# Delta stage of a recurrent megakernel: matrix L built from masked row factors, times clamped decay, times products

## The chip, the cores and the metric

The kernel runs on the 8 cores of one Trainium2 chip, as one program. Two cores share each of the four sequences of 512 tokens: each of them does the whole of the first three layers for its sequence, and half of the last. No core waits for another. The metric is the device time of one execution in microseconds (us), taken from the slowest core. The engines are named as in the profile: PE is TensorE's matmul and PEld its weight load, DVE is VectorE, ACT is ScalarE, POOL is GpSimd and SP is SyncE, which here only issues DMAs.

## The reference

Four layers of a small model, each a sequence mixer times the silu of a feed-forward. Only the mixer of layer 1 is touched, a gated delta rule over 512 tokens, with 16 value heads and 8 key heads of width 128:

```python
def step(Sm, inp):
    q_t, k_t, v_t, b_t, a_t = inp
    Sm = Sm * a_t[..., None, None]
    kv = jnp.einsum('bhk,bhkv->bhv', k_t, Sm)
    u = (v_t - kv) * b_t[..., None]
    Sm = Sm + k_t[..., None] * u[:, :, None, :]
    o = jnp.einsum('bhk,bhkv->bhv', q_t, Sm)
    return (Sm, o)
```

The kernel computes it in chunks of 128 tokens. In a chunk, u solves (I + L) u = r, where L[i, j] is, for tokens j < i, the rate beta of token i over its squared key norm, times the decay from j to i, times the product of keys i and j. Elsewhere L is zero.

## The kernel before, in words

The function `delta_rule_and_mlp` works in NG = 4 turns of HG = 4 value heads (KG = 2 key heads), each with CH = 4 chunks. Turn 0 starts near 165 us of the span, turns 1 to 3 near 290, 408 and 527 us. A matrix such as L or A of one chunk is 128 x 512: four heads of 128 x 128. Every engine follows an order written out by hand; nothing is scheduled by the compiler, and the engines meet only at semaphores. `then_inc` counts a semaphore up and `wait_ge` waits for its count. `st.link` on DVE is an increment followed by DVE's own wait for it.

At the start of a turn, DVE's `key_sums` (L1744 to L1754) works out kr2, the inverse squared key norms, then `br2` (L1753), the row factors of L with 16 columns (chunk by head), then `nbg` (L1754). Between and after come `sum_down` (L1622 or L1625, absent in turn 0), which adds the feed-forward's products of the turn before, `build_l(0)`, `build_l(1)`, and `norm(2)`, `norm(3)` (L1765), which need ACT's inverse norms (L1329). ACT needs for these PE's sums of squares (L945).

`build_l(c)` writes L of chunk c in six instructions: two of 128 x 256 (L1559) take the decay A, clamp it from below and multiply by the key products, which lie in PSUM; four of 128 x 128 (L1563) multiply each head by its row factor, a per-partition scalar of br2. Then POOL's `lower(c)` (L1416) sets to zero all that lies on and above the diagonal. Its end is the semaphore `l`.

PE's `inverse(pair, ...)` then inverts I + L for the chunks 2 pair and 2 pair + 1, by blocks that double in size at each of LV = 7 levels. Level 0 transposes L (L897) after a wait for `l`. The higher levels each do on PE two transposes (L905) and products with copies `Lc` of the first columns (L909), on DVE the masked copy W (L1594), on PE the product with W (L919) and on DVE a subtraction (L1607). At level 0 the last two are L1589 and L1601. POOL's `first_columns(pair)` (L1445) makes the copies Lc, 12 for a pair. Other work is laid between the levels: `middle_first` and `beside_first` on PE hold the projections, gates and key products, `beside_first` on DVE holds `build_a(0)` and `build_a(1)` at level 0 (L1572 to L1580), `build_l(2)` at level 1, `build_a(2)` at level 2, `build_l(3)` and `build_a(3)` at level 3.

POOL's queue in a turn is lower(0), lower(1), first_columns(0), upper(0), upper(1), lower(2), upper(2), lower(3), upper(3), decayed_queries, first_columns(1), and then the unpacking of the next turn's feed-forward weights (`finish_unit`, L219 to L229). `upper` (L1422) is the mask of the other matrix, A.

Of the kernel before, what the change touches and what calls it, by code (L numbers as in the profile page):

```python
# [16 lines left out]
P = 128  # L17
# [646 lines left out]
def delta_rule_and_mlp(nc, g, d, following, packed):  # L664
# [22 lines left out]
    with ExitStack() as ctx:  # L687
        sb = lambda n, s, t=F32: ctx.enter_context(nc.sbuf_tensor("dr_" + n, s, t))
        pre = signals(nc, ctx, "dp", "load na z az ez w lz r sp la cum ecum crow part order")
        sig = signals(nc, ctx, "dr", "wq_in wg_in cw_in wo_in proj gproj tap0 conv silu gate sq ss rn norm kt_ps kt vt_ps vt d_ps kk_ps kq_ps e_row g l0 a0 "  # L690
# [39 lines left out]
        for n, width in (("z", NT * 2 * HV), ("az", NT * 2 * HV), ("w", NT * 2 * HV), ("r", NT * 2 * HV), ("lp", NT * HV), ("la", NG * NC),  # L730
# [22 lines left out]
               "vt_ps": CH, "vt": CH, "d_ps": CH, "kk_ps": CH, "kq_ps": 2, "e_row": CH, "g": CH, "l0": CH, "a0": CH, "dcol": CH, "l": CH, "a": CH,  # L753
# [4 lines left out]
        def counts(turn):  # L758

            return lambda name, n: turn * PER[name] + n  # L760
# [34 lines left out]
        with nc.Block() as block:  # L795
# [30 lines left out]
            def _(pe):  # L826
# [21 lines left out]
                for gi in range(NG):  # L848
# [274 lines left out]
                    pe.wait_ge(sig["l0"], at("l0", 2))  # L1123
# [282 lines left out]
            def _(pool):  # L1406
# [3 lines left out]
                for gi in range(NG):  # L1410
                    at = counts(gi)

                    def lower(c):

                        pool.wait_ge(sig["l0"], at("l0", c + 1))
                        pool.affine_select(out=L[:, c], in_=L[:, c], compare_op=ALU.is_ge, fill=0.0, base=-1,  # L1416
                                           pattern=[[0, HG], [-1, P]], channel_multiplier=1).then_inc(sig["l"], 1)
# [31 lines left out]
                    lower(0)  # L1449
                    lower(1)  # L1450
                    first_columns(0)
                    upper(0)
                    upper(1)
                    lower(2)
                    upper(2)
                    lower(3)
                    upper(3)
# [11 lines left out]
            def _(dve):  # L1469
# [65 lines left out]
                for gi in range(NG):  # L1535
# [16 lines left out]
                    def build_l(c):  # L1552

                        dve.wait_ge(sig["e_row"], at("e_row", c + 1))
                        dve.wait_ge(sig["kk_ps"], at("kk_ps", c + 1))
                        kk = ps[GRAM[c]][:, 0:KG * P].rearrange("p (k n) -> p k n", k=KG)
                        for k in range(KG):
                            hh = slice(2 * k, 2 * k + 2)
                            last = dve.scalar_tensor_tensor(out=L[:, c, hh, :], in0=A[:, c, hh, :], scalar=LEAST, in1=bc(kk[:, k, :], 1, 2),  # L1559
                                                            op0=ALU.max, op1=ALU.mult)  # L1560
                        st.link(last)
                        for h in range(HG):
                            last = dve.tensor_scalar(L[:, c, h, :], L[:, c, h, :], br2[:, c * HG + h:c * HG + h + 1], None, ALU.mult)  # L1563
                        last.then_inc(sig["l0"], 1)
# [175 lines left out]
                    def key_sums():  # L1740

                        for n in range(2):
                            dve.wait_ge(sig["ksq"], at("ksq", n + 1))
                            ins = dve.tensor_reduce(kss[:, n * HG:(n + 1) * HG], (R, kd)[n][:], AX_X, ALU.add)  # L1744
                            if n == 0:
                                st.mark(ins)
                            else:
                                ins.then_inc(sig["kss"], 1)
                        dve.wait_ge(sig["kss"], at("kss", 1))
                        st.wait()  # L1750
                        st.link(dve.tensor_scalar(kr2[:], kss[:], 1e-6, None, ALU.add))
                        st.link(dve.reciprocal(kr2[:], kr2[:]))
                        st.link(dve.tensor_tensor(of_key(br2[:]), of_key(be), bc(kr2[:], 2, 2), ALU.mult))  # L1753
                        st.mark(dve.tensor_tensor(of_key(nbg[:, gi, :]), of_key(nbg[:, gi, :]), bc(kr2[:], 2, 2), ALU.mult))  # L1754
# [1043 lines left out]
```

## Time and profile before

| | us |
|---|---|
| median of three runs | 901.95 |
| the three runs | 901.95, 900.35, 987.65 |
| the profiled execution | 900.38 |
| its span on the slowest core (core 5) | 898.6 |
| spans of the eight cores | 893.4 to 898.6 |

| engine | busy us | share of the span | instructions |
|---|---|---|---|
| PE | 779.5 | 87% | 4067 |
| DVE | 635.7 | 71% | 1449 |
| ACT | 477.3 | 53% | 962 |
| POOL | 283.2 | 32% | 354 |

The span runs from the first to the last instruction on the core, and 1.8 us of the profiled execution's time lie outside it. All durations that are used come from that one execution on core 5. A timeline gives for each group of like instructions its start, the time it covers, and in brackets how long its engine stood idle before it and on what.

### The profile page before, as it was taken

The page shows a single profiled execution, that of the slowest core. Times are in us where ns is not written, and L with a number is a line of the kernel's source. Part 1 is how long each engine was busy: PE and PEld are TensorE (multiplying, and loading weights), DVE is VectorE, ACT ScalarE, POOL GpSimd, SP SyncE. Part 2 cuts the span into 40 slices and gives each one's busy share as a digit, 9 for nine tenths or more (in the row PEclk, how much of TensorE's full clock was granted, in tenths as well). Part 3 has the DMA queues.
Part 4 walks back from the last instruction along what each step waited for, and adds up shares of the span by engine and source line. Part 5 has one row for each costly group of instructions (what it writes and reads, how often), then busy time and mean ns, then how long its engine had stood idle before and what let it go on. Part 6 is the DMA issues. An engine that isn't in the chain of part 4 may idle for free. (4 is left out here: it accounts for less than half of the span.)

```text
span 898.6 us, 12443 instructions; the slowest of 8 cores (893.4 to 898.6 us)
## 1 busy us (share of the span) xinstructions
PE 779.5 (87%) x4067; PEld 585.2 (65%) x4067; DVE 635.7 (71%) x1449; ACT 477.3 (53%) x962; POOL 283.2 (32%) x354
## 2 busy tenths in 40 slices
PE   4589966588899988999979999899588999899998
PEld 2244424455896757967669767699465887667777
DVE  5999986976567967778767688655436666668862
ACT  4666614774467755577655686433333333355552
POOL 1165410739366463564536535400110000000000
PEclk9889996699999999999999999999888999799999
DMA  7000004003110003000030040000098400300000
GB/s 199 23 1 0 1 0 124 1 1 89 31 24 24 1 0 120 24 1 24 0 119 24 1 104 1 1 1 1 29 355 265 153 1 1 106 0 1 1 1 12
DMA packets 17439, 41.99 MB, mean 47 GB/s; under 512 B 7392, under 2 KB 8960, under 8 KB 15328
## 3 DMA queue, kind: packets, MB, share of 16 engines
q1 hardware_dynamic: 15712, 30.86, 12.1%
q0 software_dynamic: 1664, 10.34, 3.3%
q8 instruction: 33, 0.54, 0.2%
q14 instruction: 30, 0.25, 0.1%
HBM read 36.67 MB, written 0.26 MB: 41 GB/s over the span
## 5 line engine op out<-in xcount | busy, mean ns | idle before, releaser
L1545 DVE SCALAR_TENSOR_TENSOR dr_qkv<-bank,dr_cw,dr_qkv 128x511 f32<-128x511 f32 (+2 forms) x96 | 71.4, 747 | 7.6 <-ACT dr_qkv L1198 5.0
L1275 ACT ACTIVATE dr_X<-bank 128x256 f32<-128x256 f32 x96 | 36.0, 385 | 68.5 <-PE bank L905 68.4
L919 PEld LDWEIGHTS bank<-dr_W,dr_X 128*128 128x128 f32 x384 | 49.5, 194 | 25.1 <-DVE dr_W L1594 19.2
L854 PE MATMUL bank<-xn_fm,dr_wq 128*128 128x512 f32 x128 | 63.0, 621 | 0.0
L919 PE MATMUL bank<-dr_W,dr_X 128*128 128x128 f32 x384 | 53.0, 282 | 10.3 <-DVE dr_W L1594 10.3
L508 POOL TENSOR_TENSOR ma_dbx<-ma_u,ma_b_row 128x512 f32<-128x512 f32 x32 | 43.1, 1352 | 53.6 <-DVE ma_h L610 34.7
L1445 POOL COPY dr_Lc<-dr_L 128x256 f32<-128x256 f32 x96 | 53.9, 611 | 0.0
L1919 PE MATMUL bank<-e_part,e_w 128*128 128x512 f32 (+1 forms) x200 | 52.8, 407 | 0.6 <-DVE shared L2112 0.6
L610 DVE TENSOR_TENSOR_SCAN ma_h<-ma_da,ma_dbx 128x512 f32<-128x512 f32 x32 | 45.7, 1428 | 1.5 <-POOL ma_dbx L508 0.4
L327 PE MATMUL bank<-ma_hc,ident 128*128 128x512 f32 x64 | 35.5, 640 | 11.7 <-DVE ma_hc L575 11.6
L1919 PEld LDWEIGHTS bank<-e_part,e_w 128*128 128x128 f32 (+1 forms) x200 | 36.9, 193 | 8.9 <-DVE shared L2112 1.2
L1594 DVE TENSOR_TENSOR dr_W<-bank,dr_same 128x256 f32<-128x256 f32 x96 | 37.4, 416 | 6.3 <-PE bank L909 5.6
L2007 ACT ACTIVATE e_hp<-shared 128x512 fp32r<-128x512 f32 (+1 forms) x25 | 15.8, 632 | 47.6 <-DVE shared L2112 47.6
L1607 DVE TENSOR_TENSOR dr_Yb<-dr_Ya,bank 128x256 f32<-128x256 f32 x48 | 20.2, 422 | 29.1 <-PE bank L919 28.6
L865 PE MATMUL bank<-xn_fm,dr_wg 128*128 128x512 f32 x64 | 30.9, 606 | 8.1 <-ACT dr_gt L1233 8.1
L1071 PE MATMUL bank<-dr_wo,dr_o 128*128 128x256 f32 x128 | 31.1, 385 | 7.3 <-DVE s_mix L1706 3.1
L2366 POOL MEMSET mla_wv<- 128x512 f32 x1 | 0.5, 524 | 115.3 <-POOLq L49 115.3
L854 PEld LDWEIGHTS bank<-xn_fm,dr_wq 128*128 128x128 f32 x128 | 23.6, 199 | 20.1 <-issue 19.8
L2109 DVE TENSOR_TENSOR shared<-shared,bank 128x512 f32<-128x512 f32 (+1 forms) x25 | 17.2, 687 | 24.6 <-PE bank L1919 23.4
L1416 POOL TENSOR_SCALAR_AFFINE_SELECT dr_L<-dr_L 128x512 f32<-128x512 f32 x16 | 10.6, 663 | 72.7 <-DVE dr_L L1563 72.7
L1945 PE MATMUL bank<-e_w,e_hp 128*128 128x256 f32 (+1 forms) x200 | 32.2, 306 | 1.0 <-DVE e_hp L2061 1.0
L957 PE MATMUL bank<-xn_fm,nv_wgt 128*128 128x256 f32 x128 | 32.9, 380 | 0.0
(402 smaller groups left out, 2202.6 us busy)
## 6 DMA issues: line engine op xcount, KB each, us to landing
e_w<-in_e_w POOLq DMA_DIRECT2D x4, 1328.0 KB, 20.1
dr_wq<-in_dr_wq SPq DMA_DIRECT2D x4, 1024.0 KB, 6.1
e_w<-in_e_w POOLq DMA_DIRECT2D x1, 2560.0 KB, 28.3
e_w<-in_e_w SPq DMA_DIRECT2D x1, 2048.0 KB, 11.0
dr_wg<-in_dr_wg SPq DMA_DIRECT2D x4, 512.0 KB, 7.8
dr_wo<-in_dr_wo SPq DMA_DIRECT2D x4, 512.0 KB, 3.8
mla_wo<-in_mla_wo SPq DMA_DIRECT2D x1, 2048.0 KB, 12.4
mla_wqn<-in_mla_wqn SPq DMA_DIRECT2D x1, 1536.0 KB, 8.9
```

What stands on the lines that cost most here:

```text
L327: pe.matmul(y_ps[k][:], ident[:], hc[:, i % 4, :], start=(n == 0), stop=(n == NS - 1)).then_inc(sig["y_used"], 1)
L508: pool.tensor_tensor(dbx[:, i % 4, :], u[:, k, :], b_row[:, n % 3, :], ALU.mult).then_inc(sig["dbx"], 1)
L610: dve.tensor_tensor_scan(h[:, i % 2, :], da[:, i % DA, :], dbx[:, i % 4, :], 0.0, ALU.mult, ALU.add).then_inc(sig["h"], 1)
L854: last = pe.matmul(ps[TILE[i]][:], wq[:, k, i * P:(i + 1) * P], xn_fm[:, k, :], start=(k == 0), stop=(k == K2 - 1))
L919: last = pe.matmul(ps[WB[j]][:, HW + q * P:HW + (q + 1) * P], X[:, j, q, :], W[:, j, of_pair(q)], start=True, stop=True)
L957: last = pe.matmul(ps[MLP][:, n * HS:(n + 1) * HS], w_[:, gi % 2, k, f * P:(f + 1) * P], xn_fm[:, k, z_ * HS:(z_ + 1) * HS], start=(k == 0 ...
L1275: act.activation(X[:, j].rearrange("p q n -> p (q n)"), ps[XB[j]][:, 0:HW], ACT.Copy).then_inc(sig["xt"], 1)
L1445: pool.tensor_copy(Lc[:, j, s - 1, :].rearrange("p (h n b) -> p h n b", h=HG, n=1 << s), L[:, c].rearrange("p h (b two n) -> p h two n b", ...
L1545: ins = dve.scalar_tensor_tensor(out=qkv[:, i, n:], in0=ps[TILE[i]][:, 0:S - n], scalar=cw[:, i, 3 - n:4 - n], in1=qkv[:, i, n:], op0=ALU. ...
L1594: dve.tensor_tensor(blocks(W[:, j]), blocks(ps[WB[j]][:, 0:HW]), bc(same[s - 1][:], 2, 1 << s), ALU.mult).then_inc(sig["w"], 1)
L1919: last = pe.matmul(ps[2 * (u % 2) + n][0:rows(u), :], l, r, start=(i == 0), stop=(i == len(terms) - 1))
L1945: last = pe.matmul(half_bank(4, t), part_, w2[0:rows(u), u, :], start=(u == 0 and t % 2 == 0 and n == 0), stop=(u == NU - 1 and n == 1), s ...
```

## The change

The mask moves from the end of L's construction to its start. POOL no longer masks the finished L. It reads the row factors of chunk c from br2, repeated over 128 columns, masks them, and writes them to L. DVE multiplies that by the clamped decay in one instruction of 128 x 512, and then by the key products in two of 128 x 256. The per-head products with a row factor are gone. DVE's last product is now what the semaphore `l` counts; POOL's select counts `lm`, and a semaphore `br2` tells POOL that the row factors are there. Before it writes L of a turn, POOL waits for the transposes of the turn before.

POOL's order in a turn is now lower(0) to lower(3), first_columns(0), upper(0) to upper(3), and the rest as it was. PE's wait ahead of the first inverse asks for the finished L of two chunks where it asked for the L that was not yet masked.

```diff
@@ PE
-                    pe.wait_ge(sig["l0"], at("l0", 2))
+                    pe.wait_ge(sig["l"], at("l", 2))
                     inverse(0, middle_first, beside_first)
@@ POOL
                     def lower(c):
-                        pool.wait_ge(sig["l0"], at("l0", c + 1))
-                        pool.affine_select(out=L[:, c], in_=L[:, c], compare_op=ALU.is_ge, fill=0.0, base=-1,
-                                           pattern=[[0, HG], [-1, P]], channel_multiplier=1).then_inc(sig["l"], 1)
+                        pool.wait_ge(sig["br2"], at("br2", 1))
+                        if gi:
+                            pool.wait_ge(sig["w_ps"], counts(gi - 1)("w_ps", (c // 2) * NQ + c % 2 + 1))
+                        pool.affine_select(out=L[:, c], in_=bc(br2[:, c * HG:(c + 1) * HG], 2, P), compare_op=ALU.is_ge, fill=0.0, base=-1,
+                                           pattern=[[0, HG], [-1, P]], channel_multiplier=1).then_inc(sig["lm"], 1)
...
-                    lower(0)
-                    lower(1)
+                    for c in range(CH):
+                        lower(c)
                     first_columns(0)
-                    upper(0)
-                    upper(1)
-                    lower(2)
-                    upper(2)
-                    lower(3)
-                    upper(3)
+                    for c in range(CH):
+                        upper(c)
@@ DVE
-                    def build_l(c):
-                        dve.wait_ge(sig["e_row"], at("e_row", c + 1))
-                        dve.wait_ge(sig["kk_ps"], at("kk_ps", c + 1))
-                        kk = ps[GRAM[c]][:, 0:KG * P].rearrange("p (k n) -> p k n", k=KG)
-                        for k in range(KG):
-                            hh = slice(2 * k, 2 * k + 2)
-                            last = dve.scalar_tensor_tensor(out=L[:, c, hh, :], in0=A[:, c, hh, :], scalar=LEAST, in1=bc(kk[:, k, :], 1, 2),
-                                                            op0=ALU.max, op1=ALU.mult)
-                        st.link(last)
-                        for h in range(HG):
-                            last = dve.tensor_scalar(L[:, c, h, :], L[:, c, h, :], br2[:, c * HG + h:c * HG + h + 1], None, ALU.mult)
-                        last.then_inc(sig["l0"], 1)
+                    def build_l(c, steps=(0, 1)):
+                        if 0 in steps:
+                            dve.wait_ge(sig["e_row"], at("e_row", c + 1))
+                            dve.wait_ge(sig["lm"], at("lm", c + 1))
+                            st.link(dve.scalar_tensor_tensor(out=flat(L[:, c]), in0=flat(A[:, c]), scalar=LEAST, in1=flat(L[:, c]),
+                                                             op0=ALU.max, op1=ALU.mult))
+                        if 1 in steps:
+                            dve.wait_ge(sig["kk_ps"], at("kk_ps", c + 1))
+                            kk = ps[GRAM[c]][:, 0:KG * P].rearrange("p (k n) -> p k n", k=KG)
+                            for k in range(KG):
+                                hh = slice(2 * k, 2 * k + 2)
+                                last = dve.tensor_tensor(L[:, c, hh, :], L[:, c, hh, :], bc(kk[:, k, :], 1, 2), ALU.mult)
+                            last.then_inc(sig["l"], 1)
@@ DVE, key_sums
-                        st.link(dve.tensor_tensor(of_key(br2[:]), of_key(be), bc(kr2[:], 2, 2), ALU.mult))
+                        dve.tensor_tensor(of_key(br2[:]), of_key(be), bc(kr2[:], 2, 2), ALU.mult).then_inc(sig["br2"], 1)
+                        dve.wait_ge(sig["br2"], at("br2", 1))
```

The tables of semaphores and of their counts per turn lose `l0` and gain `br2` (1) and `lm` (4).

## Rows read from the trace of the kernel before

**Rows 1.** The page: busy times, group of L1416

```profile
PE 779.5 (87%) x4067; PEld 585.2 (65%) x4067; DVE 635.7 (71%) x1449; ACT 477.3 (53%) x962; POOL 283.2 (32%) x354
...
L1416 POOL TENSOR_SCALAR_AFFINE_SELECT dr_L<-dr_L 128x512 f32<-128x512 f32 x16 | 10.6, 663 | 72.7 <-DVE dr_L L1563 72.7
```

**Rows 2.** L1563 over the run (min/median/max ns)

```profile
L1563 DVE TENSOR_SCALAR dr_L<-dr_L,dr_br x64: 279/281/289, 171.1 to 556.8; 128x128 f32<-128x128 f32 x64
```

**Rows 3.** Timeline of DVE, turn 1: start us, us, what, [idle before <-releaser]

```profile
295.64 0.18 DVE L1753 TENSOR_TENSOR dr_br<-dr_be_all,dr_kr 128x16 f32<-128x16 f32 x1
295.85 0.17 DVE L1754 TENSOR_TENSOR dr_nbg<-dr_nbg,dr_kr 128x16 f32<-128x16 f32 x1
295.94 0.42 DVE L1622 COPY nv_acc<-bank 128x256 f32<-128x256 f32 x1
296.28 0.74 DVE L1559 SCALAR_TENSOR_TENSOR dr_L<-dr_A,bank 128x256 f32<-128x256 f32 x2
297.06 0.88 DVE L1563 TENSOR_SCALAR dr_L<-dr_L,dr_br 128x128 f32<-128x128 f32 x4
...
298.96 0.88 DVE L1563 TENSOR_SCALAR dr_L<-dr_L,dr_br 128x128 f32<-128x128 f32 x4
299.75 0.42 DVE L1622 COPY nv_acc<-bank 128x256 f32<-128x256 f32 x1
300.31 1.28 DVE L1765 TENSOR_TENSOR dr_qkv<-dr_qkv,bank 128x512 f32<-128x512 f32 x2
```

**Rows 4.** Timeline of PE, turn 1, same columns

```profile
297.86 1.02 PE L945 MATMUL bank<-dr_sq,ones 128*128 128x512 f32 x2
299.89 1.36 PE L897 MATMUL bank<-ident,dr_L 128*128 128x128 f32 x8 [1.01 <-DVE dr_L L1563]
...
307.93 1.09 PE L919 MATMUL bank<-dr_W,dr_X 128*128 128x128 f32 x8
...
311.59 0.66 PE L919 MATMUL bank<-dr_W,dr_X 128*128 128x128 f32 x4
```

**Rows 5.** Timeline of POOL, turn 1

```profile
298.01 0.63 POOL L1416 TENSOR_SCALAR_AFFINE_SELECT dr_L<-dr_L 128x512 f32<-128x512 f32 x1 [10.37 <-DVE dr_L L1563]
...
300.49 7.25 POOL L1445 COPY dr_Lc<-dr_L 128x256 f32<-128x256 f32 x12
```

**Rows 6.** Timeline of PE, turn 1, the transposes of the second pair

```profile
337.88 1.07 PE L897 MATMUL bank<-ident,dr_L 128*128 128x128 f32 x8 [0.16 <-DVE dr_Y L1607]
```

**Rows 7.** Timeline of ACT, turn 1

```profile
299.62 1.24 ACT L1329 ACTIVATE bank<-bank,dr_qb 128x512 f32<-128x512 f32 x2
```

**Rows 8.** Timeline of DVE, turn 1, level 1 of the inverse

```profile
307.40 0.74 DVE L1594 TENSOR_TENSOR dr_W<-bank,dr_same 128x256 f32<-128x256 f32 x2
...
310.97 0.75 DVE L1594 TENSOR_TENSOR dr_W<-bank,dr_same 128x256 f32<-128x256 f32 x2
```

**Rows 9.** Timeline of DVE, turn 0

```profile
175.02 1.28 DVE L1765 TENSOR_TENSOR dr_qkv<-dr_qkv,bank 128x512 f32<-128x512 f32 x2 [1.37 <-ACT bank L1329]
...
187.18 0.75 DVE L1559 SCALAR_TENSOR_TENSOR dr_L<-dr_A,bank 128x256 f32<-128x256 f32 x2 [1.72 <-ACT dr_A L1247]
...
189.43 0.75 DVE L1594 TENSOR_TENSOR dr_W<-bank,dr_same 128x256 f32<-128x256 f32 x2
```

**Rows 10.** Timeline of PE, turn 0

```profile
189.90 1.16 PE L919 MATMUL bank<-dr_W,dr_X 128*128 128x128 f32 x8 [0.98 <-DVE dr_W L1594]
```

**Rows 11.** L1601, first in 302.6 to 303.6 us, then in 340.9 to 342 us

```profile
L1601 DVE TENSOR_TENSOR dr_Ya<-ident,dr_W x2: 615/783/951, 302.2 to 302.7; 128x256 f32<-128x256 f32 x2
L1601 DVE TENSOR_TENSOR dr_Ya<-ident,dr_W x2: 620/620/621, 341.0 to 341.5; 128x256 f32<-128x256 f32 x2
```

**Rows 12.** L1445 in 302.0 to 303.5 us

```profile
L1445 POOL COPY dr_Lc<-dr_L x3: 651/906/1007, 301.7 to 303.2; 128x256 f32<-128x256 f32 x3
```

**Rows 13.** L1660, two SBUF inputs of 128x512, over the run

```profile
L1660 DVE TENSOR_TENSOR dr_kd<-dr_ktok,dr_dcol x12: 681/858/1711, 233.2 to 619.7; 128x512 f32<-128x512 f32 x12
```

**Rows 14.** L508, a two-input product of POOL, over the run

```profile
L508 POOL TENSOR_TENSOR ma_dbx<-ma_u,ma_b_row x32: 1254/1272/2187, 36.6 to 118.1; 128x512 f32<-128x512 f32 x32
```

More of the change, by code:

```diff
@@ L689, in delta_rule_and_mlp @@
         pre = signals(nc, ctx, "dp", "load na z az ez w lz r sp la cum ecum crow part order")
-        sig = signals(nc, ctx, "dr", "wq_in wg_in cw_in wo_in proj gproj tap0 conv silu gate sq ss rn norm kt_ps kt vt_ps vt d_ps kk_ps kq_ps e_row g l0 a0 "
+        sig = signals(nc, ctx, "dr", "wq_in wg_in cw_in wo_in proj gproj tap0 conv silu gate sq ss rn norm kt_ps kt vt_ps vt d_ps kk_ps kq_ps e_row g br2 lm a0 "
                                      "dcol l a qg ksq kss rk lc w_ps w dy_ps xt_ps xt xy kept ks r u_ps u qs o_ps o1 osq oss orn o3 kd dst s y_ps y order porder")
@@ L752, in delta_rule_and_mlp @@
         PER = {"proj": CT, "gproj": HG, "tap0": CT, "conv": CT, "silu": CT, "gate": HG, "sq": KG, "ss": KG, "rn": KG, "norm": KG, "kt_ps": 2, "kt": 2, "ksq": 2, "kss": 1, "rk": 1,
-               "vt_ps": CH, "vt": CH, "d_ps": CH, "kk_ps": CH, "kq_ps": 2, "e_row": CH, "g": CH, "l0": CH, "a0": CH, "dcol": CH, "l": CH, "a": CH,
+               "vt_ps": CH, "vt": CH, "d_ps": CH, "kk_ps": CH, "kq_ps": 2, "e_row": CH, "g": CH, "br2": 1, "lm": CH, "a0": CH, "dcol": CH, "l": CH, "a": CH,
                "qg": CH, "lc": 2 * NX, "kept": 2 * NQ, "w_ps": 2 * NQ, "w": 2 * NQ, "dy_ps": 2 * NX, "xt_ps": 2 * NX, "xt": 2 * NX, "xy": 2 * NQ, "ks": CH, "r": CH,
```

## The prediction

> **What bounds the kernel now.** The page comes first. PE is busy for 87% of the span and the other engines for less, and POOL's select on L stands there with 72.7 us of idle time ahead of it, all of it waiting for DVE [rows 1]. That idle time belongs to an engine that is 32% busy and is worth nothing by itself. The reader should see in that row only where the hop is: the select is 0.63 to 0.66 us long and lies between DVE's last product on L and PE's transposes of L.
>
> The timelines of turn 1 say what the hop costs. Turns 2 and 3 repeat it within 0.02 us, 118.5 and 236.9 us later, so it counts three times. DVE ends the row factors at 295.64 + 0.18 = 295.82, writes `nbg`, adds a product of the feed-forward, builds L of chunk 0 from 296.28 to 297.94 and L of chunk 1 up to 298.96 + 0.88 = 299.84, then adds a second product, and starts the norms at 300.31 [rows 3]. PE has done its last sum of squares at 298.88, stands for 1.01 us and transposes L from 299.89 to 301.25; eight transposes take 1.07 where nothing holds them, so the second four waited for the second select, which, 0.07 us behind DVE's end and 0.63 long, ends near 300.54 [rows 4 to 6]. DVE's norms do not wait for L. They wait for ACT's first inverse norm, halfway through a pair that starts at 299.62, near 300.24 [rows 7]. From 300.31 on DVE is without a gap up to the copies W of level 1, which start at 307.40, the first being ready near 307.81 [rows 8]. PE's product with the first W starts at 307.93, and there it had not stood idle either [rows 4]. So two chains arrive there nearly together: PE's, which hangs on the finished L, and DVE's, which hangs on the inverse norms and on its own queue. At level 2 the first W is ready near 311.38 and PE comes at 311.59 [rows 4, 8]: DVE has 0.2 us to spare.
>
> Turn 0 differs. DVE stands for 1.37 us ahead of the norms, waiting for ACT. Later build_l(2) waits for a decay of ACT's until 187.18, W of level 2 follows at 189.43, and PE stood for 0.98 us on it [rows 9, 10].
>
> **The change, part by part.**
>
> *Removed from the path: POOL's hop.* PE's second four transposes no longer wait for a select. If L of chunk 1 came at the old 299.84, PE would do all eight in 1.07 us and be done at 300.96, 0.3 us earlier. That alone moves the product with W by at most the distance between PE's start, 307.93, and the first W, 307.81, less one semaphore's 0.07 us: 0.05 us.
>
> *DVE's instructions for one chunk.* Before: a pair of 0.74 us, a gap of 0.04, four products that take 0.88 to their end, 281 ns each; 296.28 to 297.94 is 1.66 us [rows 2, 3]. After: one instruction of 128x512, for which the shortest row of that size with two SBUF inputs gives 0.68 us [rows 13]; the link's 0.04; two products with PSUM, which I cost like the two of before, 0.74. The sum is 1.46 us, 0.20 less for a chunk. Sixteen chunks make 3.2 us of DVE time, nearly all of it off the path, as follows.
>
> *DVE's new wait, ahead of build_l(0).* POOL can start when br2 is there: 295.82 plus the 0.07 us that POOL needed after DVE's end at 297.94 [rows 3, 5], so at 295.89. With 0.63 us for the select the mask is there at 296.52, and DVE starts at 296.59 instead of 296.28: +0.31 us. Behind that waiting instruction stand, on DVE, both chunks of L, two sums, the norms, W of level 0 and the queue up to W of level 1. The copy ahead of it covers 296 to 296.3 and nothing else covers it. That the select now reads a column repeated 128 times is a form no row shows. The bounds are 0.63 us, the select that reads L, and 1.27 us, a POOL product with two full inputs [rows 14]; it has one input as the select of before, so I take 0.63.
>
> *DVE's new instruction beside POOL.* All four selects now run in a row, from 295.89 to about 298.3, and then the copies, while DVE runs an instruction whose two inputs, A and L, both lie in SBUF. Before, L's first product had one input in SBUF and one in PSUM, and POOL was idle beside it. The nearest rows: L1601, also with two SBUF inputs, takes 620 ns beside an idle POOL, and beside POOL's copies one of two took 615 and the other 951; the copies went from 651 to 1007 ns [rows 11, 12]. L1660, of the same size as the new instruction, has 681 ns at best, 858 in the middle and 1711 at worst [rows 13]. The price is 0 below and 1.03 above, which was beside POOL's long products; beside operations of 0.6 us such as these I take 0.33, the second L1601. The Trainium skill (SBUF — State Buffer, section "Who interferes with whom") says that a DVE instruction with two SBUF inputs contends with a GpSimd instruction that reads SBUF, and that the one that comes first holds the shared pair for its whole length. The rows agree with a stall but not always with a full one; what the full one makes is a rival below.
>
> *The sum for turns 1 to 3.* L(0): starts 0.31 late, +0.33 of contention, 0.20 shorter: done at 298.38 instead of 297.94, +0.44. The second chunk starts as much later, and a copy or a last select of POOL stands beside it: +0.33 - 0.20, so L(1) comes at 300.41 instead of 299.84, +0.57. Between L(1) and the norms stands one copy; what follows a copy starts 0.34 us after it, so before, the norms could have started at 299.75 + 0.34 = 300.09, and 0.2 us of their 300.31 was waiting for ACT [rows 3]. Now the copy starts 0.57 later and the norms at 300.66, 0.35 late. DVE's chain then brings the first W 0.35 later, to 308.16, and PE's product starts at 308.23 instead of 307.93: +0.3 us. PE's own chain gives nearly the same: transposes from 300.46 to 301.53 instead of 301.25, +0.28. Level 2's 0.2 us saved in build_l(2) meets DVE's spare time there and gives nothing, and build_l(3) likewise. Three turns: +0.9 us.
>
> *Turn 0.* Nothing waits for L ahead of the norms: DVE's 1.37 us of slack hides the +0.6. At level 2 build_l(2) lies on the path, between ACT's decay and W, and POOL stands idle: -0.2 us, the whole saving.
>
> *POOL's moved selects.* lower(2) and lower(3) go ahead of the 12 copies and cost those 1.2 us, but the 12 take 7.25 us from 300.49 on and serve six levels, of which only the first is under way at 307.93 [rows 4, 5]; at 0.6 us each they stay ahead. At 295.89 POOL has been idle for 8.2 us (10.37 us before 298.01 [rows 5]), so its queue delays none of the selects. upper(0) follows the copies as before. The waits for the transposes of the turn before are long satisfied. No DMA and no step of SP moves.
>
> The total is 0.9 - 0.2 = +0.7 us on the profiled execution's 900.38. That execution and the two close runs shown, 900.35 and 901.95, have a mean of 900.9 (the third, 987.65, stands far apart), and the shown median is the upper of them; from 900.9 the forecast is **901.6 us**.
>
> **The rivals.**
>
> *Faster, by the time that PE gains.* If the contention is nil and the moved selects take POOL's copies out of the way of DVE's instructions between 300 and 307 us, DVE gives up some of what L1601 lost there (0.33 us) and PE's 0.3 comes through: -0.3 us in three turns and -0.2, so 900.9 - 1.1 = 899.8 us. For it speaks the first L1601, which lost nothing. Against it: the copies after the first must still wait for L(1), so they lie where they lay.
>
> *Slower, the full lock.* It sits at DVE's `nbg` and at both new instructions. `nbg` has two SBUF inputs too, and if POOL's first select comes ahead of it DVE stands 0.6 us; then each new instruction waits for a whole select or copy, 0.6 us. This is 0.6 + 0.31 + 0.6 + 0.6 - 0.4 = 1.7 us on L(1), 1.4 to 1.5 on the norms after their slack, 4.3 us in three turns: 900.9 + 4.3 - 0.2 = 905.0 us. It decides from the point where the norms' slack of 0.2 us is used up. The middle of L1660, 0.18 us over its best, speaks against it [rows 13]. It is the rule of the Trainium skill's page on the SBUF, taken at its word.
>
> *Slower still, the repeated column.* At 1.27 us for each select the first mask comes 0.6 later, and the four selects last until 301, so the first new instruction finds a longer one in its way: some +2.4 us in three turns, 908 us. Only the bound speaks for it.
>
> *The change does not shorten the wait.* This is in the forecast: PE waits as long as before, because DVE now waits for POOL ahead of its work where POOL waited behind it.
>
> **How the numbers follow.** Forecast 0.55, PE's gain 0.17, full lock 0.2, slow select 0.05, none of these 0.03. The range reaches from the first rival, less 0.6 us, what the lower of the runs shown lies under their mean, to the full lock: 899.2 to 905.0; outside stand the slow select, the rest and the tails. About 2%, 18 us, is what a measurement of this kernel can tell from no change, and no case reaches it: faster 0.02, within 0.95, slower 0.03.
>
> **What would show it.** In turn 1: the new 128x512 instruction starting 0.7 to 0.8 us after the row factors and lasting near 1.0 us in turns 1 to 3 and 0.68 at chunks 2 and 3; selects of 0.63 us; PE's first transposes in one block of 1.07 us, after 1.0 to 1.7 us of idle time; the norms at 4.8 us after the row factors' end instead of 4.5; the product with W at 12.4 instead of 12.1. It is wrong if the norms still start on ACT's inverse norms, if the selects last over 0.8 us, or if a later level changes by more than 0.2 us.

## The result, and the profile after

The changed kernel takes 902.72 us (median of 20 runs), the kernel before 900.69 (20 runs). The ratio is 1.0021, 95% interval 1.0012 to 1.0030: 1.9 us more, between 1.1 and 2.7. Timed a second time, on another occasion, it gave 1.0041, interval 1.0013 to 1.0068. Both comparisons leave out runs in which one die ran at a lower clock, which the medians hold, so the ratio is not exactly theirs. The forecast was 901.6 us, +0.7 us, with a range that holds the time. But the whole interval of the difference lies above that 0.7, and the 1.9 is 2.7 times what the sum said.

From the page of the changed kernel, its head line, the busy times and the group of the copies Lc:

```profile
span 900.8 us, 12423 instructions; the slowest of 8 cores (895.6 to 900.8 us)
...
PE 779.7 (87%) x4067; PEld 585.7 (65%) x4067; DVE 635.0 (70%) x1401; ACT 477.5 (53%) x962; POOL 284.4 (32%) x354
...
L1448 POOL COPY dr_Lc<-dr_L 128x256 f32<-128x256 f32 x96 | 53.8, 612 | 4.5 <-DVE dr_L L1563 4.5
```

DVE has 48 instructions less and 0.7 us less busy time than the table of before shows, where 3.2 us were to go: most of the rest came back as time that DVE stood inside its instructions, as the next rows show. The copies Lc now show idle time of POOL ahead of them, waiting for DVE's last product on L. The select, which stood in [rows 1] with 72.7 us of idle time, is gone from the page's groups.

This is the new instruction of 128x512 over core 5 (min/median/max ns):

```profile
L1556 DVE SCALAR_TENSOR_TENSOR dr_L<-dr_A,dr_L x16: 684/806/1174, 174.0 to 555.0; 128x512 f32<-128x512 f32 x16
```

It takes 684 ns where nothing is beside it, as forecast from [rows 13], and up to 1174. Turn 1 on the same core, DVE first (start us, us, what, [idle before <-releaser]); it answers to [rows 3, 8]:

```profile
294.65 0.17 DVE L1753 TENSOR_TENSOR dr_br<-dr_be_all,dr_kr 128x16 f32<-128x16 f32 x1
...
295.64 1.02 DVE L1556 SCALAR_TENSOR_TENSOR dr_L<-dr_A,dr_L 128x512 f32<-128x512 f32 x1 [0.27 <-POOL dr_L L1419]
296.69 0.75 DVE L1563 TENSOR_TENSOR dr_L<-dr_L,bank 128x256 f32<-128x256 f32 x2
...
297.70 1.17 DVE L1556 SCALAR_TENSOR_TENSOR dr_L<-dr_A,dr_L 128x512 f32<-128x512 f32 x1
298.90 0.75 DVE L1563 TENSOR_TENSOR dr_L<-dr_L,bank 128x256 f32<-128x256 f32 x2
...
299.91 1.27 DVE L1766 TENSOR_TENSOR dr_qkv<-dr_qkv,bank 128x512 f32<-128x512 f32 x2
...
306.89 0.74 DVE L1594 TENSOR_TENSOR dr_W<-bank,dr_same 128x256 f32<-128x256 f32 x2
```

POOL, which answers to [rows 5]:

```profile
294.90 2.85 POOL L1419 TENSOR_SCALAR_AFFINE_SELECT dr_L<-dr_br 128x512 f32<-128x512 f32 x4 [8.25 <-DVE dr_br L1753]
297.69 0.62 POOL L1448 COPY dr_Lc<-dr_L 128x256 f32<-128x256 f32 x1
299.72 6.39 POOL L1448 COPY dr_Lc<-dr_L 128x256 f32<-128x256 f32 x11 [1.40 <-DVE dr_L L1563]
```

And PE, which answers to [rows 4]:

```profile
299.71 1.09 PE L897 MATMUL bank<-ident,dr_L 128*128 128x128 f32 x8 [1.82 <-DVE dr_L L1563]
...
305.71 1.94 PE L854 MATMUL bank<-xn_fm,dr_wq 128*128 128x512 f32 x4
307.48 0.61 PE L919 MATMUL bank<-dr_W,dr_X 128*128 128x128 f32 x4
```

The row factors' instruction starts at 294.65, and from that moment all times below are counted, since what lies ahead of the stage differs by up to some microseconds from run to run. The first new instruction comes at 0.99 us, when POOL's first select is done. POOL's second select is then under way. The first select of 0.63 us started at 294.90 and the second follows 0.59 behind it, so it ends near 296.12; DVE's instruction ends at 296.66, 0.54 later. The hold goes both ways: the third select, which starts while DVE's instruction is under way, takes 1.08 us.

```profile
296.07 1.08 POOL L1419 TENSOR_SCALAR_AFFINE_SELECT dr_L<-dr_br 128x512 f32<-128x512 f32 x1
```

So the fourth ends only at 297.74. The second new instruction starts at 297.70. POOL's first copy Lc had started at 297.69 and ends near 298.32; DVE's instruction ends at 298.87, 0.55 later. L of chunk 1 is ready at 299.65, 5.00 us after the start of the row factors, where before it was 4.20. PE has stood for 1.82 us by then, does the eight transposes in one block of 1.09 us, and comes to the product with W with no further idle time at 307.48: 12.83 against 12.29 in [rows 3, 4].

For every kernel below the same marks were read on all eight cores; the table gives the medians over the cores, us after the start of the row factors' instruction. In turns 1 to 3 the medians agree within about 0.02 us between turns unless the table says otherwise. Single cores lie within a few hundredths, but for the races told under E1, for turn 2 of E3, where the W product comes between 12.36 and 12.57, and for E4, whose turn 2 reaches 12.30 on one core; turn 0 scatters more. "L(1)" is the end of DVE's last product on L of chunk 1, "W product" the start of PE's L919 at level 1.

| kernel | L(1) | norms | transposes | W product, turns 1 to 3 | W product, turn 0 | W product of level 5, turn 0 |
|---|---|---|---|---|---|---|
| before | 4.19 | 4.67 | 4.25 | 12.28 | 13.50 | 37.42 |
| changed | 5.00 | 5.26 | 5.06 | 12.83 | 13.27 | 37.21 |
| E1, first copy held | 4.52 | 4.77 | 4.57 | 12.34 | 13.66 | 37.62 |
| E2, no meeting | 4.19 | 4.67 | 4.25 | 12.02 | 13.77 | 37.67 |
| E3, mask at the end | 4.14, turn 2: 4.27 | 4.67 | 4.20 | 12.23, turn 2: 12.54 | 13.28 | 37.85 |
| E4, no mask | 4.19 | 4.67 | 4.24 | 12.01 | 13.20 | 37.45 |
| E5, fills for selects | 4.51 | 4.76 | 4.56 | 12.34 | 13.30 | 37.12 |
| E6, sum first | 3.98 | 4.67 | 4.03 | 12.28 | 13.81 | 37.49 |
| E7 and E9, paced copies | 3.98 | 4.67 | 4.03 | 11.80 | 12.86 | 36.30 |
| E8, before with paced copies | 4.19 | 4.67 | 4.25 | 12.28 | 12.44 | 36.30 |

The later levels keep the distance: at level 6 in turns 1 to 3 the W product is at 41.04 before and 41.54 changed. So three turns cost 0.5 to 0.55 us each, turn 0 gives back 0.21, and the stretches sum to +1.3 to +1.4 us, inside the interval of 1.1 to 2.7 but 0.5 below its middle. The whole of a turn scatters by 1 to 4 us between cores, so the profile can't say whether the rest lies outside these stretches.

### The profile page after: what moved, and what is told of

Read it like the earlier page. It is cut to its first block and busy times, and to the rows that moved or that the text cites. A ratio compares the mean times of both kernels' runs of the same rounds, so it can differ in the third digit from the quotient of the medians.

```text
span 900.8 us, 12423 instructions; the slowest of 8 cores (895.6 to 900.8 us)
## 1 busy us (share of the span) xinstructions
PE 779.7 (87%) x4067; PEld 585.7 (65%) x4067; DVE 635.0 (70%) x1401; ACT 477.5 (53%) x962; POOL 284.4 (32%) x354
## 5 line engine op out<-in xcount | busy, mean ns | idle before, releaser
L919 PEld LDWEIGHTS bank<-dr_W,dr_X 128*128 128x128 f32 x384 | 49.0, 191 | 22.6 <-DVE dr_W L1594 15.5
L508 POOL TENSOR_TENSOR ma_dbx<-ma_u,ma_b_row 128x512 f32<-128x512 f32 x32 | 43.2, 1355 | 53.1 <-DVE ma_h L610 34.6
L919 PE MATMUL bank<-dr_W,dr_X 128*128 128x128 f32 x384 | 51.7, 278 | 8.7 <-DVE dr_W L1594 8.7
L327 PE MATMUL bank<-ma_hc,ident 128*128 128x512 f32 x64 | 36.4, 654 | 11.7 <-DVE ma_hc L575 11.5
L1071 PEld LDWEIGHTS bank<-dr_wo,dr_o 128*128 128x128 f32 x128 | 23.4, 190 | 14.9 <-issue 6.8
```

The costliest lines, as they stand in the source:

```text
L327: pe.matmul(y_ps[k][:], ident[:], hc[:, i % 4, :], start=(n == 0), stop=(n == NS - 1)).then_inc(sig["y_used"], 1)
L508: pool.tensor_tensor(dbx[:, i % 4, :], u[:, k, :], b_row[:, n % 3, :], ALU.mult).then_inc(sig["dbx"], 1)
L919: last = pe.matmul(ps[WB[j]][:, HW + q * P:HW + (q + 1) * P], X[:, j, q, :], W[:, j, of_pair(q)], start=True, stop=True)
L1071: last = pe.matmul(out_cols, o[:, c % 2, h, :], wo[:, h, :], start=(h == 0), stop=(h == HG - 1))
```

## The experiments

Two theories stood at the start. **A, the meeting:** a POOL instruction under way when DVE's new instruction comes holds that until it ends, which makes L(1) late and PE's chain with it. **B, elsewhere:** the time hangs on the selects' place or on something outside the stretch.

### E1: the first copy held back

```diff
 for c in range(CH):
     lower(c)
+pool.wait_ge(sig["l"], at("l", 2))
 first_columns(0)
```

> The changed kernel, with one wait added: POOL starts the copies Lc only when L of both chunks is finished. Theory A (a POOL instruction that is under way when DVE's two-SBUF-input instruction comes holds it until it ends; that makes L of chunk 1 late, and PE's product with W at level 1 with it): the second 128x512 instruction takes 0.68 us on every core in place of 1.17, the first stays at 1.02; L of chunk 1 is done 4.5 us after the start of the row factors in turns 1 to 3 (5.00 in the changed kernel, 4.19 before), and the product with W starts at 12.35 (12.83 and 12.28). Run: 0.48 us less in each of three turns, 1.4 us below the changed kernel, within 0.3 us of before. Theory B (the extra time does not hang on this meeting but on the select's place or on something outside the stretch): the product with W stays at 12.8, and the time 1.9 us above before.

Measured: 901.11 us, ratio 1.0014 (1.0001 to 1.0027). The second new instruction takes 0.68 us on every core and in every turn of 1 to 3, L(1) comes at 4.52 and the W product at 12.34. One wait on POOL, with nothing taken away, gives back 0.49 us of the 0.55. Theory A holds for these turns, and B falls for them: the select stands where it stood. The total says less. It is 1.3 us above before (0.1 to 2.4), where within 0.3 us was expected; turn 0 is 0.2 us later than before instead of 0.2 earlier, and the marks sum to +0.4. The changed kernel was not timed beside it. So what the wait gives back rests on the marks, and the part of the 1.9 us that the marks do not reach stays open.

The changed kernel makes the same experiment by itself. On core 4 in turn 1 DVE's second instruction and POOL's first copy start in the same hundredth. DVE there:

```profile
294.30 1.02 DVE L1556 SCALAR_TENSOR_TENSOR dr_L<-dr_A,dr_L 128x512 f32<-128x512 f32 x1 [0.28 <-POOL dr_L L1419]
...
296.35 0.68 DVE L1556 SCALAR_TENSOR_TENSOR dr_L<-dr_A,dr_L 128x512 f32<-128x512 f32 x1
...
305.07 0.74 DVE L1594 TENSOR_TENSOR dr_W<-bank,dr_same 128x256 f32<-128x256 f32 x2
```

POOL there:

```profile
293.55 2.85 POOL L1419 TENSOR_SCALAR_AFFINE_SELECT dr_L<-dr_br 128x512 f32<-128x512 f32 x4 [8.25 <-DVE dr_br L1753]
296.35 1.18 POOL L1448 COPY dr_Lc<-dr_L 128x256 f32<-128x256 f32 x1
297.89 6.39 POOL L1448 COPY dr_Lc<-dr_L 128x256 f32<-128x256 f32 x11 [0.36 <-DVE dr_L L1563]
```

Here the copy takes 1.18 us in place of 0.62 and the new instruction 0.68 in place of 1.17; the W product comes at 12.35. Over the two profiles of the changed kernel DVE won 3 of 48 such races. In all 48 the two starts lie within 0.01 us of each other, too near for the rows to tell beforehand who wins; who does decides 0.48 us.

### E2: no meeting at all

```diff
-for c in range(CH):
-    lower(c)
-first_columns(0)
+lower(0)
+pool.wait_ge(sig["ls"], at("ls", 1))      # DVE's first 128x512 instruction is done
+lower(1)
+pool.wait_ge(sig["l"], at("l", 2))
+first_columns(0)
+lower(2)
+lower(3)
 for c in range(CH):
     upper(c)
```

> The changed kernel with POOL's order rewritten so that nothing of POOL runs beside DVE's two new instructions of chunks 0 and 1: select of chunk 0; the select of chunk 1 only when DVE has finished the first 128x512 instruction; the copies only when L of both chunks is finished; then the selects of chunks 2 and 3. Theory A: both 128x512 instructions take 0.68 us, L of chunk 1 is done at 4.2 us after the start of the row factors (5.00 in the changed kernel, 4.19 before), the norms start at 4.67 as before, held by ACT, PE's chain comes 0.27 us earlier than before since its transposes run in one block, but DVE's chain holds the product with W at 12.2 to 12.3. Run: equal to before less 0.2 us of turn 0, 1.7 us below the changed kernel. Theory B: still 1 us or more above before.

Measured: 900.26 us, ratio 1.0004 (0.9990 to 1.0019). Both new instructions take 0.68 to 0.69 us, and L(1) is back at 4.19. Two things were not as expected. The W product comes at 12.02 and not at 12.2 to 12.3: DVE's chain behind the norms, 6.84 us long from the norms to W where it was 7.09 before, did not hold it there. And turn 0 is 0.25 us later than before. The marks sum to -0.5 us, which the interval of the time, -0.9 to +1.7 us, holds.

### E3: DVE's shorter build alone, mask at the end

```diff
-for k in range(KG): ... dve.scalar_tensor_tensor(out=L[:, c, hh, :], in0=A[:, c, hh, :], scalar=LEAST, in1=bc(kk[:, k, :], 1, 2), ...)
-st.link(last)
-for h in range(HG): ... dve.tensor_scalar(L[:, c, h, :], L[:, c, h, :], br2[:, c * HG + h:c * HG + h + 1], None, ALU.mult)
+st.link(dve.scalar_tensor_tensor(out=L[:, c], in0=A[:, c], scalar=LEAST, in1=bc(br2[:, c * HG:(c + 1) * HG], 2, P),
+                                 op0=ALU.max, op1=ALU.mult))
+for k in range(KG): ... dve.tensor_tensor(L[:, c, hh, :], L[:, c, hh, :], bc(kk[:, k, :], 1, 2), ALU.mult)
```

> The kernel before with one part of the change alone: DVE builds L in three instructions (clamped decay times row factors in one of 128x512, with the row factors read as a repeated column; then two products with PSUM), and POOL masks the finished L as before. Theory A: 0.2 us less DVE time for a chunk; the second 128x512 instruction meets POOL's select of chunk 0 and takes about 1.0 us, so L of chunk 1 is ready at 4.1 against 4.19 before; the product with W stays at 12.2 to 12.3 in turns 1 to 3, turn 0 gains 0.2 us: -0.3 us in all. Theory C (shorter DVE work is worth its length on the path): -0.2 us for each of the 16 chunks, -3 us in all.

Measured: 899.65 us, ratio 1.0006 (0.9995 to 1.0017). Theory C falls: its -3 us lie far outside the interval of -0.5 to +1.5 us. In turns 1 and 3 the numbers are those of theory A, L(1) at 4.14 and the W product at 12.23. The first select of chunk 0 meets the second build, in turn 1 on core 5, DVE and then POOL:

```profile
293.59 0.68 DVE L1557 SCALAR_TENSOR_TENSOR dr_L<-dr_A,dr_br 128x512 f32<-128x512 f32 x1
...
295.31 1.00 DVE L1557 SCALAR_TENSOR_TENSOR dr_L<-dr_A,dr_br 128x512 f32<-128x512 f32 x1
```

```profile
295.13 0.63 POOL L1416 TENSOR_SCALAR_AFFINE_SELECT dr_L<-dr_L 128x512 f32<-128x512 f32 x1 [10.19 <-DVE dr_L L1561]
297.16 0.63 POOL L1416 TENSOR_SCALAR_AFFINE_SELECT dr_L<-dr_L 128x512 f32<-128x512 f32 x1 [1.40 <-DVE dr_L L1561]
```

The select ends at 295.76 and DVE's instruction at 296.31, 0.54 us later: the same rule at another place. In turn 2 DVE is 0.13 us later, and its chain behind the norms meets POOL's copies in another phase and is 7.41 us long in place of 7.08, so that the W product comes at 12.54. The 0.3 us that were expected to be gained do not show in the marks, which sum to +0.6 us, 0.43 of them by level 5 of turn 0; the time can't tell the two apart.

### E4: no mask on L

```diff
-lower(0)
-lower(1)
 first_columns(0)
 ...
-last.then_inc(sig["l0"], 1)
+last.then_inc(sig["l"], 1)
```

> The kernel before without POOL's select on L: L is left unmasked and goes to PE straight from DVE, so the hop is gone at no price (this part of the computation is left out). Theory A (DVE's own chain behind ACT's inverse norms holds the product with W whatever L does): transposes start at 4.25 as before and take 1.09 in place of 1.36, norms at 4.67, product with W at 12.2 against 12.28; the run is 0.1 to 0.4 us below before. Theory D (PE's chain is what holds, the first rival of the prediction): product with W at 12.0, 0.3 us less in each turn, 1.0 us or more below before.

Measured: 898.18 us, ratio 0.9986 (0.9975 to 0.9997), 1.3 us below before. It is the number of theory D, 12.01, and not theory A's 12.2. PE in turn 1 on core 5, from the transposes to the W product, and then DVE's W:

```profile
296.04 1.09 PE L897 MATMUL bank<-ident,dr_L 128*128 128x128 f32 x8 [1.00 <-DVE dr_L L1559]
...
303.81 0.78 PE L919 MATMUL bank<-dr_W,dr_X 128*128 128x128 f32 x5
```

```profile
303.31 0.74 DVE L1590 TENSOR_TENSOR dr_W<-bank,dr_same 128x256 f32<-128x256 f32 x2
```

From the start of eight unbroken transposes PE needs 7.77 us to the W product; so it does in the changed kernel (299.71 to 307.48), in E1 and E2. Before, with the two halves apart, it needed 8.04 [rows 4]. So PE's chain gave the 0.27 us. DVE's first W is ready near 303.71, 0.1 us ahead of PE's product, which follows W by 0.06 us where it waits for it: DVE was not behind, since its own chain had become 0.25 us shorter, 6.84 in place of 7.09. The copies started 0.6 us sooner than before and met it in another phase.

### E5: fills in place of the selects of chunks 1 to 3

```diff
-pool.affine_select(out=L[:, c], in_=bc(br2[...], 2, P), ...)
+if c == 0: pool.affine_select(out=L[:, c], in_=bc(br2[...], 2, P), ...)
+else:      pool.memset(L[:, c], 0.0)
```

> The changed kernel with POOL's selects of chunks 1 to 3 replaced by a fill with zeros, which reads nothing (the row factors of these chunks are left out, so L is zero there). Theory A1 (the shared thing is what POOL reads): the first 128x512 instruction, which has a fill beside it, takes 0.68 us in place of 1.02; the second still meets a copy, which reads, and takes 0.9 to 1.1. Theory A2 (any POOL instruction holds DVE): the first takes as long as the fill that is under way lasts, plus 0.56 us, so 0.9 us or more.

Measured, in one execution: 899.65 us. DVE's two instructions in turn 1 on core 5, and POOL beside them:

```profile
292.51 0.69 DVE L1559 SCALAR_TENSOR_TENSOR dr_L<-dr_A,dr_L 128x512 f32<-128x512 f32 x1 [0.28 <-POOL dr_L L1420]
...
294.25 1.00 DVE L1559 SCALAR_TENSOR_TENSOR dr_L<-dr_A,dr_L 128x512 f32<-128x512 f32 x1
```

```profile
291.77 0.64 POOL L1420 TENSOR_SCALAR_AFFINE_SELECT dr_L<-dr_br 128x512 f32<-128x512 f32 x1 [8.25 <-DVE dr_br L1756]
292.35 1.45 POOL L1423 MEMSET dr_L<- 128x512 f32 x3
294.06 0.64 POOL L1451 COPY dr_Lc<-dr_L 128x256 f32<-128x256 f32 x1 [0.25 <-DVE dr_L L1566]
296.09 0.67 POOL L1451 COPY dr_Lc<-dr_L 128x256 f32<-128x256 f32 x1 [1.40 <-DVE dr_L L1566]
```

The first has fills of 0.5 us beside it from start to end and takes 0.69 us, on all cores and in all turns. The second meets a copy that ends near 294.70 and itself ends near 295.25, 0.55 later, on all cores in turns 1 to 3. It is what POOL reads that holds DVE, not that POOL works. The rule of the Trainium skill (SBUF — State Buffer, section "Who interferes with whom") says just this, that two SBUF inputs contend with a GpSimd instruction that reads SBUF and not with one that only writes it, and that the shared ports are an exclusive lock; the trace agrees, with 0.69 us beside fills and 1.00 beside a copy.

The second meeting costs 0.32 us here, and not the 0.49 of the changed kernel. No select was held, so POOL was free when L of chunk 0 was ready, and its copy started 0.06 us behind that and 0.19 ahead of DVE's instruction; in the changed kernel it starts 0.25 behind, in the same moment as DVE's.

### E6 to E9: which chain holds

E6 is E2 with the feed-forward's second sum ahead of build_l(0), where it fills DVE's wait for the mask:

```diff
 sum_down(gi - 1, 0)
+sum_down(gi - 1, 1)
 build_l(0)
-sum_down(gi - 1, 1)
 build_l(1)
```

> The kernel without the meeting, with one more edit: the second sum of the feed-forward's products goes ahead of build_l(0), so that it fills DVE's wait for the first mask. L of chunk 1 is done at 3.9 us after the start of the row factors in place of 4.19, and PE's transposes start at 3.97. If PE's chain alone holds the product with W, it comes at 11.7 in turns 1 to 3; if DVE's chain with its meetings with the copies Lc holds it now, at 11.9 to 12.1. I expect the second: 12.0, and the run equal to the kernel without the meeting within 0.3 us.

Measured: 901.05 us, ratio 0.9999 (0.9961 to 1.0037). L(1) comes at 3.98, for the select of chunk 1 now ends too late by 0.07 us. But the W product is at 12.28, later than E2's 12.02 although PE is 0.2 us earlier. PE's row at the W product, and DVE's rows before it:

```profile
305.17 0.94 PE L919 MATMUL bank<-dr_W,dr_X 128*128 128x128 f32 x6 [0.30 <-DVE dr_W L1599]
```

```profile
302.44 0.48 DVE L1585 TENSOR_SCALAR dr_G<-dr_G 128x512 f32<-128x512 f32 x1
302.83 0.42 DVE L1577 TENSOR_SCALAR dr_gl<-dr_G 128x4 f32<-128x4 f32 x1
...
304.02 0.77 DVE L1585 TENSOR_SCALAR dr_G<-dr_G 128x512 f32<-128x512 f32 x1
304.71 0.74 DVE L1599 TENSOR_TENSOR dr_W<-bank,dr_same 128x256 f32<-128x256 f32 x2
```

PE stands for 0.30 us and waits for W. DVE's L1585 takes 0.77 us in place of 0.42 and L1577 0.42 in place of 0.17, beside copies and selects. Here it is DVE's chain that holds, and POOL sets its length. In E2 these four instructions lost together as much; what is longer than there is the pair L1606, 1.74 us in place of E2's 1.45, since here both meet a copy that came first and in E2 one:

```profile
299.44 1.74 DVE L1606 TENSOR_TENSOR dr_Ya<-ident,dr_W 128x256 f32<-128x256 f32 x2
```

My 12.0 was 0.3 us off, because I took that chain's meetings as they had been in E2.

E7 is E6 with these meetings taken away, by pacing POOL:

```diff
-first_columns(0)
+first_columns(0, (1, 2))                  # levels 1 and 2 at once
+pool.wait_ge(sig["a0"], at("a0", 2))      # build_a(0) and build_a(1) are done
 lower(2)
+first_columns(0, (3,))
+pool.wait_ge(sig["a0"], at("a0", 3))
 lower(3)
+first_columns(0, (4, 5, 6))
```

> The same, and POOL's copies Lc of the first pair paced: those of levels 1 and 2 at once, then nothing until build_a(0) and build_a(1) are done, then the select of chunk 2 and the copies of level 3, and after build_a(2) the rest. DVE's instructions between the norms and W of level 1 then meet none of POOL, 1.1 us less: its first W is ready near 10.9 us after the start of the row factors, PE's chain holds alone, and the product with W starts at 11.7 in turns 1 to 3 (12.28 before, 12.83 in the changed kernel). In turn 0 DVE holds it, and it comes 0.5 to 1 us earlier than before's 13.50. Run: 0.5 us in each of three turns and 0.5 or more in turn 0, 2 to 2.5 us below before. Rival: the copies of later levels come late, or level 2 or 3 gives the time back, and the run is equal to before.

Measured: 897.95 us, ratio 0.9981 (0.9947 to 1.0016); its clearer timing is E9. DVE in turn 1 on core 5 from level 0 to W of level 1, then POOL, then PE:

```profile
298.52 1.14 DVE L1610 TENSOR_TENSOR dr_Ya<-ident,dr_W 128x256 f32<-128x256 f32 x2
...
300.84 0.42 DVE L1589 TENSOR_SCALAR dr_G<-dr_G 128x512 f32<-128x512 f32 x1
...
302.12 0.42 DVE L1589 TENSOR_SCALAR dr_G<-dr_G 128x512 f32<-128x512 f32 x1
302.45 0.75 DVE L1603 TENSOR_TENSOR dr_W<-bank,dr_same 128x256 f32<-128x256 f32 x2
```

```profile
292.23 0.64 POOL L1419 TENSOR_SCALAR_AFFINE_SELECT dr_L<-dr_br 128x512 f32<-128x512 f32 x1 [8.27 <-DVE dr_br L1762]
293.73 0.63 POOL L1419 TENSOR_SCALAR_AFFINE_SELECT dr_L<-dr_br 128x512 f32<-128x512 f32 x1 [0.87 <-DVE dr_L L1564]
296.02 2.41 POOL L1448 COPY dr_Lc<-dr_L 128x256 f32<-128x256 f32 x4 [1.66 <-DVE dr_L L1572]
302.27 0.76 POOL L1419 TENSOR_SCALAR_AFFINE_SELECT dr_L<-dr_br 128x512 f32<-128x512 f32 x1 [3.83 <-DVE dr_A L1586]
302.98 1.17 POOL L1448 COPY dr_Lc<-dr_L 128x256 f32<-128x256 f32 x2
```

```profile
296.01 1.09 PE L897 MATMUL bank<-ident,dr_L 128*128 128x128 f32 x8 [0.79 <-DVE dr_L L1572]
...
303.78 1.05 PE L919 MATMUL bank<-dr_W,dr_X 128*128 128x128 f32 x8
```

L1610, the two instructions that took 1.48 us beside the copies in the kernel before, take 1.14, and DVE's first W is ready near 302.86, 10.9 us after the row factors, 1.3 us sooner than before. PE's chain holds alone and needs its 7.77 us. The W product is at 11.80 in turns 1 to 3, a gain of 0.48, and turn 0 gains 0.64 there and 1.12 by level 5. The 11.80 is 0.1 us later than the 11.7 expected, as L of chunk 1 came at 3.98 and not at 3.9.

> The kernel with paced copies once more, on the same chip as the changed kernel, since its interval was wide. In its one profile it gained 0.48 us in each of turns 1 to 3 and 1.1 us in turn 0 up to level 5 of the inverse, 2.5 us in all; the time should be 2.0 to 3.0 us below before. If the stretches after the first pair's inverse give it back, it is within 1 us of before.

E9 is the same kernel again: 897.49 us against 900.77, ratio 0.9967 (0.9950 to 0.9985), 3.0 us faster than before and clear of the uncertainty; the marks repeat within 0.03 us and sum to -2.6. The rival, that later levels give it back, falls: at level 6 it is 40.51 against 41.04.

E8 puts nearly the same pacing into the kernel before, with the mask at the end and the sums where they were:

```diff
-first_columns(0)
+first_columns(0, (1, 2))
+pool.wait_ge(sig["a0"], at("a0", 2))
+first_columns(0, (3,))
+lower(2)
+pool.wait_ge(sig["a0"], at("a0", 3))
+first_columns(0, (4, 5, 6))
 ...
-lower(2)
```

> The kernel before (mask at the end) with the same pacing of the copies. PE's chain behind the second select holds the product with W at 12.2 to 12.3 us in turns 1 to 3, so the pacing alone gives nothing there; turn 0, where DVE's chain holds, gains 0.5 to 1 us. If instead DVE's chain was what held in turns 1 to 3, as the prediction had it, the product with W comes at 11.3 to 11.8.

Measured: 899.10 us, ratio 0.9998 (0.9968 to 1.0028). In turns 1 to 3 the W product stays at 12.28: there PE's chain behind the second select holds, and shortening DVE's gives nothing: DVE's first W is ready at 11.23 us, over 1 us before PE comes. In turn 0, where DVE's holds, it gains 1.06 us, and the same 1.12 by level 5 as E7. The time does not show this 1.1 us, but its interval, -2.9 to +2.5 us, is too wide to deny it. So in turns 1 to 3 pacing pays only once PE's chain is short too; E7 shortens it by the early mask and the sum moved ahead.

### E10: the changed kernel again

> The changed kernel once more, beside it. The stretch up to the product with W gives +0.55 us in each of turns 1 to 3 and -0.2 us in turn 0 up to level 5: +1.4 us on before, and 3.5 to 4.5 us above the kernel with paced copies. The core on which DVE wins the meeting with the first copy of a turn should show the product with W at 12.35 there, and the others 12.83.

Measured: 903.67 us, ratio 1.0041 (1.0013 to 1.0068). The marks repeat within 0.04 us, with one race of 24 won by DVE, and there 12.35. It stands 6.2 us above E9, timed beside it. The marks give 1.03 us a turn in three turns (12.83 less 11.80) and 0.9 by level 5 of turn 0 (37.21 less 36.30), together 4.0. The intervals of the two against the kernel before, +1.2 to +6.1 us and -1.4 to -4.5, allow 4.0, but part of the difference may lie where the marks do not reach; this stays open.

## Why the prediction was off, point by point

**What bounds the stage.** Right that DVE's and PE's chains arrive at level 1 nearly together, and that POOL's idle 72.7 us were worth nothing. Wrong that DVE's chain is fixed by ACT's inverse norms. Its start is, at 4.67; its length of 7.1 us holds over 1 us of waiting on POOL, and was 6.84 in E2 and 5.8 in E7. I costed it as if POOL's shift left it alone.

**The select and the wait ahead of build_l(0).** Right. The repeated column costs nothing: 0.63 us a select, the lower bound. DVE starts at 0.99, forecast 0.95.

**DVE's instructions.** Right: 0.68 to 0.69 us alone, 0.75 for the two products.

**The first meeting.** 0.34 us measured, 0.33 forecast. It was taken from one row of L1601 that happened to fit.

**The second meeting.** This is the term that was mis-sized: 0.49 us, not 0.33. Two steps to it failed. The first is the reading of the rows. I wrote that they "agree with a stall but not always with a full one"; they agree with a full one. A DVE instruction of 128x512 with two SBUF inputs that comes while POOL reads ends 0.54 to 0.56 us after POOL's instruction, in all four places shown here and on all cores; alone it lasts 0.68, so 0.13 us of it run before it is held. In E1 it comes 0.05 us before the end of the fourth select and takes its 0.68 us. L1660 does so already in the kernel before: of the twelve in [rows 13] six meet no POOL and take 0.68 to 0.69 us, and six end 0.54 to 0.55 us after a POOL product. The middle of 858 is no half stall but the mean of one held instruction and one that was not. The longest:

```profile
470.21 1.71 DVE L1660 TENSOR_TENSOR dr_kd<-dr_ktok,dr_dcol 128x512 f32<-128x512 f32 x1
```

```profile
470.11 1.27 POOL L224 TENSOR_TENSOR nv_wgt<-nv_wgt,shared 128x512 f32<-128x512 f32 x1
```

The L1601 of 615 ns in [rows 11] was not a half stall either: it met only the last 0.14 us of a copy, and the next copy, which came behind it, took the 1007 ns of [rows 12].

The second step is POOL's timetable. The sum let the four selects run in a row to 298.3, 2.7 us after the start of the row factors. They end at 3.1, because the third was held by DVE's first new instruction for 0.45 us; this hold of POOL stood in the sum at nothing. POOL's first copy waits for L of chunk 0, and DVE's next instruction of that kind comes one sum later, 0.25 us behind L. A free POOL would start the copy 0.06 us behind L, as in E5, where the meeting cost 0.32 us; a POOL still busy with its fourth select starts it just as DVE comes, and almost the whole copy, 0.62 us, lies ahead of DVE. So 0.33 was near what the meeting costs without the held select, and the first meeting makes the second one dearer.

**The sum.** L(1) was to come at 4.77 and came at 5.00, so the W product at 12.83 and not at 12.59: 0.55 us a turn and not 0.3, three times. Of the 0.23 us, 0.16 are the second meeting and 0.04 the start; the rest is a few hundredths in the gaps between instructions. In turns 1 to 3 the changed kernel is held by PE's chain (5.06 + 7.77), which the prediction had 0.02 us short of DVE's. With 0.55 in place of 0.3 a turn the prediction's sum is +1.4 us, as the marks have it; the 0.5 us from there to the measured 1.9 are not located.

**Turn 0.** The sum was right, -0.2, but not as told. From level 1 to level 2 the changed kernel is 0.18 us faster, which is build_l(2), as forecast. It is also 0.23 earlier at level 1 and loses 0.26 between levels 2 and 3, neither of which the prediction has. The 0.26 is one of its own signs of being wrong, a later level that changes by more than 0.2 us. What the experiments do to turn 0 (13.20 to 13.81 in kernels that differ only in POOL's order) shows how much of it is phase.

**The rivals.** The full lock had the right mechanism and too high a price. It charged a whole POOL instruction at three places, 1.4 us on the norms; DVE's `nbg` came ahead of the first select and was not held, and the first instruction found its POOL instruction a quarter over; the norms came 0.59 us late and not 1.4. The first rival, PE's gain, was priced at 0.3 us a turn on the ground that DVE's chain must let it through; E4 and E2 show 0.26 once the meetings are gone. The slow select did not occur; its 908 us would take its 2.4 us in each turn, not in three together.

## What to carry to other kernels

When work moves to POOL or from a PSUM operand to an SBUF one, list which DVE instructions now have two SBUF inputs (and those with one that were seen to suffer, as L1585 in E6), lay POOL's reads beside them in time, and charge each meeting with what is left of the first-comer. Charge POOL too when it comes second, since what it then does late can meet DVE's next instruction. A wait on POOL that costs it idle time can be the cheapest edit: one line gave 0.49 us at the W product in each of three turns here. Where two chains arrive together, shorten both: the early mask alone lost 1.9 us, the paced copies alone gave nothing in three of four turns, and both together, with one sum moved ahead, gave 3.0 us.

## What the runs showed of the hardware that was not expected

The hold is exact and repeats: DVE's new instruction ended 0.54 to 0.56 us after POOL's in the changed kernel (twice), E3 and E5, on all eight cores, while beside fills, which read nothing, it took the 0.69 us that it takes alone. It goes both ways: a select that came second took 1.08 us in place of 0.63 and a copy 1.18 in place of 0.62, both ending 0.49 to 0.5 us after DVE's instruction. With starts within 0.01 us of each other either engine could win, and the one that did not lost 0.49 or 0.56 us. And DVE's small instructions pay too: L1577 on 4 columns took 0.42 us beside POOL's reads in E6, and the same instruction, there L1581, 0.17 in E7.
